# A GRU cell and a FitzHugh-Nagumo RK4 step on eight cores: VectorE's order in stage 2 rearranged, half by half

## Chip, cores, metric

The kernel runs on all 8 cores of one Trainium2 chip. The batch of 64 is cut into 8 parts of 8, one for each core; the cores never talk to one another. The metric is device microseconds of the slowest core, from the first to the last instruction and what lies around them. Times in this text are microseconds (us), unless marked ns.

## What is computed

Two recurrent layers over 64 time steps, each added to its input. The first is a GRU cell with 512 features; the second is a network of 512 FitzHugh-Nagumo oscillators, integrated with one classical Runge-Kutta step (four stages) for each time step, driven by the output of the first.

```python
def cell(h, x):                                   # layer 1, h starts as cond
    gi = x @ W_ih + b_ih
    gh = h @ W_hh + b_hh
    r = sigmoid(i_r + h_r)
    z = sigmoid(i_z + h_z)
    n = tanh(i_n + r * h_n)
    h_new = (1.0 - z) * n + z * h
x = x + hs                                        # its output drives layer 2

def _derivative(q, p, drive, coupling, bias):     # layer 2, q and p start as cond
    dq = q - q ** 3 / 3.0 - p + drive + tanh(q) @ coupling.T + bias
    dp = EPSILON * (q + ALPHA - BETA * p)
# RK4: dq1..dq4 from q, q + DT/2*dq1, q + DT/2*dq2, q + DT*dq3
q_next = clip(q + DT / 6.0 * (dq1 + 2 * dq2 + 2 * dq3 + dq4), -20, 20)
x = x + q_trace
```

## The kernel before

Features lie on the partitions, in four blocks of 128 (KC = 4), and the 8 sequences of a core are the columns; a state is a 128x32 tile and half a state (two blocks) a 128x16 tile. Every float32 operand of TensorE is split into a high and a low float16 part, and products are taken as high times high, high times low and low times high.

A time step t has four Runge-Kutta stages, numbered n = 4t + s with s from 0 to 3. The stage of the change is s = 2, whose result is the q that stage 3 starts from. The work of one stage goes round four engines:

- ScalarE (`tanh`, lines 434 to 443) takes q of a half as soon as VectorE has it and writes its tanh twice: the high part in float16 into `mov` (line 442, semaphore `th_done`) and the whole in float32 into `t32` (line 443, `t32_done`; the trace calls the tile t). It does half 0, then half 1.
- VectorE (`low_tanh`, line 703) subtracts the one from the other for each half, which is the low part of `mov` (`tl_done`).
- TensorE (`stage`, lines 280 to 305) does 32 matmuls of 128x32. The first 16 use the low part of the coupling weights: 8 wait for `th_done` of half 0, 8 for `th_done` of half 1. The last 16 use the high part of the weights: the first 4 wait for `tl_done` of half 0, the next 4 for `tl_done` of half 1, then `cur_sum` tells that output half 0 is ready; the last 8 wait for nothing more and end with `cur_sum` of output half 1.
- VectorE meanwhile forms the cubic term (`square`, line 717, tile sq; `cubic`, tile v) and `base` (`add_base`), and then, for each half, `add_low` (tile part: the low columns of the PSUM bank times a constant plus base; waits for `cur_sum`) and `next_q` (the high columns of the bank plus part; it waits for its own half's `part_done`). Most of these go through the helper `stt` at line 623.

GpSimd adds up the slow terms (`lin` for the stages, `zs` for the recovery variable), forms the GRU's candidate input, and adds x and h (`residual`, line 540, tile x, released by `h_done`), which VectorE's `drive` (tile E) reads.

The GRU of the next time step is woven in. On TensorE the order of a time step is: stage 0, reset sums, stage 1, update sums, stage 2, stage 3, candidate sums, and stage 0 of the next. Each of the three GRU blocks has 32 matmuls of 128x32. Between stage 2 and stage 3 there is none, except that in 12 of the time steps a row of the later input projection stands there (`late_input_row`, line 250, 12 matmuls of 128x256 at line 231). On VectorE, `keep` (line 670, tile zd = update gate times (h - n); it waits for the gate from ScalarE) and `new_h` (line 676, tile h = zd + n) stand among the instructions behind stage 2. `h_done` then releases ScalarE's `high_h` (line 395, behind the four tanh of stage 3 in its queue), VectorE's `low_h` and through them the candidate sums.

Every engine's order is written out by hand and runs in order; no planner moves anything. An engine whose next instruction waits holds all behind it. VectorE's list for a time step is at lines 803 to 877; that of stage 2 and of what follows:

```python
add_low(n + 2, 0)
add_term(t, 3, 3)
add_low(n + 2, 1)
next_q(n + 2, 0)
keep(t + 1)
next_q(n + 2, 1)
new_h(t + 1)
square(n + 3)
low_tanh(n + 3, 0)
cubic(n + 3)
low_tanh(n + 3, 1)
low_h(t + 2)
add_base(t, 3)
drive(t + 1)
add_low(n + 3, 0)
```

`add_term(t, 3, 3)` adds the third q to the linear term of stage 3 (tile lin), which `add_base(t, 3)` reads.

Of the kernel before, what the change touches and what calls it, by code (L numbers as in the profile page):

```python
# [49 lines left out]
def gru_fhn(nc, x, cond, w_ih, w_hh, vecs_in, coupling, out):  # L50
# [39 lines left out]
    def term(s, i):  # L90

        return TIMES[s] * (H[s][i] - (H[0][0] if i == 0 else 0))
# [12 lines left out]
    with ctx:  # L105
# [75 lines left out]
        def flat(t):  # L181
            return t[:, :, :].rearrange("p k b -> p (k b)")
# [438 lines left out]
        def _(dve):  # L621
            def stt(o, a, k, b, op0=ALU.mult, op1=ALU.add):
                return nc.vector.scalar_tensor_tensor(out=o, in0=a, scalar=k, in1=b, op0=op0, op1=op1)  # L623

            def axpy(o, a, k, b):

                return stt(flat(o), flat(a), k, flat(b))

            def columns(b, part, n=KC, first=0):

                return b[:, first * SLOT:(first + n) * SLOT].rearrange("p (k c) -> p k c", c=SLOT)[:, :, (HI, LO)[part]]
# [9 lines left out]
            def reset_low(g):  # L641

                dve.wait_ge(rn_sum, g + 1)
                stt(r0[:, :, :], columns(rn_b, 1), GRU_INV, gate_cols(ROW_R, KC, g)).then_inc(r0_done, 1)

            def reset_high(g):

                dve.wait_ge(r0_done, g + 1)
                stt(r1[:, :, :], columns(rn_b, 0), GRU_INV, r0[:, :, :]).then_inc(r1_done, 1)

            def state_side_low(g):

                stt(hn0[:, :, :], columns(rn_b, 1, KC, KC), GRU_INV, hn_bias[:, :, :]).then_inc(hn0_done, 1)

            def state_side_high(g):
                dve.wait_ge(hn0_done, g + 1)
                stt(hn1[:, :, :], columns(rn_b, 0, KC, KC), GRU_INV, hn0[:, :, :]).then_inc(hn1_done, 1)

            def update_low(g):
                dve.wait_ge(z_sum, g + 1)  # L660
                stt(z0[:, :, :], columns(z_b, 1), GRU_INV, gate_cols(ROW_Z, KC, g)).then_inc(z0_done, 1)

            def update_high(g):
                dve.wait_ge(z0_done, g + 1)
                stt(z1[:, :, :], columns(z_b, 0), GRU_INV, z0[:, :, :]).then_inc(z1_done, 1)

            def keep(g):
                dve.wait_ge(zg_done, g + 1)
                dve.wait_ge(hmn_done, g + 1)
                nc.vector.tensor_tensor(flat(zd), flat(zg), flat(hmn), ALU.mult).then_inc(zd_done, 1)  # L670

            def new_h(g):
                dve.wait_ge(zd_done, g + 1)
                if g > 0:
                    dve.wait_ge(x1_done, g)
                nc.vector.tensor_tensor(flat(h), flat(zd), flat(n_gate), ALU.add).then_inc(h_done, 1)
# [13 lines left out]
            def add_term(t, s, i):  # L690

                if i == 0:
                    first = (None, w1, w1x2, w1d3)[s]
                    dve.wait_ge((None, w1_done, w1x2_done, w1d3_done)[s], t + 1)
                    axpy(lin[s], z, term(s, 0), first).then_inc(lin_done[s], 1)
                else:
                    dve.wait_ge(lin_done[s], (s + 1) * t + i)
                    axpy(lin[s], q[i - 1], term(s, i), lin[s]).then_inc(lin_done[s], 1)

            def low_tanh(n, hf):  # L700
                k0, k1 = HALVES[hf]
                dve.wait_ge(t32_done, 2 * n + hf + 1)
                nc.vector.tensor_tensor(mov[n % 2][:, k0:k1, LO], t32[:, k0:k1, :], mov[n % 2][:, k0:k1, HI],  # L703
                                        ALU.subtract).then_inc(tl_done, 1)

            def clip_q(t):

                dve.wait_ge(q_done, 8 * t)
                nc.vector.tensor_scalar(flat(q[0]), flat(qraw), -CLAMP, CLAMP, ALU.max, ALU.min).then_inc(clip_done, 1)

            def square(n):
                s = n % 4
                if s == 0:
                    dve.wait_ge(clip_done, n // 4 + 1)
                else:
                    dve.wait_ge(q_done, 2 * n)
                nc.vector.tensor_tensor(flat(sq), flat(q[s]), flat(q[s]), ALU.mult).then_inc(sq_done, 1)  # L717

            def cubic(n):

                s = n % 4
                dve.wait_ge(sq_done, n + 1)
                stt(flat(v), flat(sq), LINEAR[s] / CUBE[s], flat(q[s]), ALU.subtract, ALU.mult).then_inc(v_done, 1)

            def add_base(t, s):
                n = 4 * t + s
                dve.wait_ge(v_done, n + 1)
                if s == 0:
                    dve.wait_ge(w1_done, t + 1)
                else:  # L730
                    dve.wait_ge(lin_done[s], (s + 1) * (t + 1))
                axpy(base, v, -CUBE[s], lin[s]).then_inc(base_done, 1)

            def add_low(n, hf):
                k0, k1 = HALVES[hf]
                if hf == 0 and n % 4 == 0:
                    dve.wait_ge(base_done, n + 1)
                dve.wait_ge(cur_sum, 2 * n + hf + 1)
                if hf == 0 and n % 4 > 0:
                    dve.wait_ge(base_done, n + 1)  # L740
                stt(part[:, k0:k1, :], columns(cur[n % 2][hf], 1, k1 - k0), C_OUT[n % 4], base[:, k0:k1, :]).then_inc(part_done, 1)

            def next_q(n, hf):
                k0, k1 = HALVES[hf]
                o = q[n % 4 + 1] if n % 4 < 3 else qraw
                dve.wait_ge(part_done, 2 * n + hf + 1)
                stt(o[:, k0:k1, :], columns(cur[n % 2][hf], 0, k1 - k0), C_OUT[n % 4], part[:, k0:k1, :]).then_inc(q_done, 1)
# [55 lines left out]
            for t in range(T):  # L803
                more = t + 1 < T
                n = 4 * t

                if t > 0:
                    clip_q(t)
                low_tanh(n, 0)
                square(n)  # L810
                low_tanh(n, 1)
                cubic(n)
                add_base(t, 0)
                add_term(t, 1, 0)
                add_low(n, 0)
                add_low(n, 1)
                next_q(n, 0)
                next_q(n, 1)
                add_term(t, 1, 1)

                square(n + 1)
                low_tanh(n + 1, 0)
                cubic(n + 1)
                low_tanh(n + 1, 1)
                add_base(t, 1)
                if more:
                    if t + 1 == HALF_T:
                        dve.wait_ge(gi_done, 7 + MG)
                    reset_low(t + 1)
                    state_side_low(t + 1)  # L830
                    reset_high(t + 1)
                add_low(n + 1, 0)
                if more:
                    state_side_high(t + 1)
                add_low(n + 1, 1)
                next_q(n + 1, 0)
                next_q(n + 1, 1)
                add_term(t, 2, 2)

                square(n + 2)  # L840
                low_tanh(n + 2, 0)
                cubic(n + 2)
                low_tanh(n + 2, 1)
                if t + 1 == STEPS:
                    dve.wait_ge(gi_done, 7)
                if more:
                    update_low(t + 1)
                add_base(t, 2)
                if more:
                    update_high(t + 1)  # L850
                add_low(n + 2, 0)
                add_term(t, 3, 3)
                add_low(n + 2, 1)
                next_q(n + 2, 0)
                if more:
                    keep(t + 1)
                next_q(n + 2, 1)

                if more:
                    new_h(t + 1)  # L860
                square(n + 3)
                low_tanh(n + 3, 0)
                cubic(n + 3)
                low_tanh(n + 3, 1)
                if t + 2 < T:
                    low_h(t + 2)
                add_base(t, 3)
                if more:
                    drive(t + 1)
                add_low(n + 3, 0)  # L870
                if more:
                    next_z(t + 1)
                add_low(n + 3, 1)
                next_q(n + 3, 0)
                next_q(n + 3, 1)
                if more:
                    first_sum(t + 1)
# [35 lines left out]
```

## Time and profile before

| what | us |
|---|---|
| median of 3 runs (lowest, highest) | 469.49 (469.24, 473.42) |
| the profiled execution's own time | 470.11 |
| its span, core 0, the slowest | 468.2 |
| spans of the other cores | 463.3 to 467.5 |
| TensorE busy, core 0 | 413.1 (88%) |
| VectorE busy, core 0 | 430.4 (92%) |
| ScalarE busy, core 0 | 295.7 (63%) |
| GpSimd busy, core 0 | 222.5 (48%) |

The span runs from the first to the last instruction of the slowest core; its own time has 1.9 us more. Matmuls and the small VectorE instructions are pipelined: the next one may start before the one ahead has ended, so a busy share is no measure of how many more would fit. In the rows below a start is counted from the start of the span.

### The profile page before, as it was taken

The page shows a single profiled execution, that of the slowest core. Times are in us where ns is not written, and L with a number is a line of the kernel's source. Part 1 is how long each engine was busy: PE and PEld are TensorE (multiplying, and loading weights), DVE is VectorE, ACT ScalarE, POOL GpSimd, SP SyncE. Part 2 cuts the span into 40 slices and gives each one's busy share as a digit, 9 for nine tenths or more (in the row PEclk, how much of TensorE's full clock was granted, in tenths as well). Part 3 has the DMA queues.
Part 4 walks back from the last instruction along what each step waited for, and adds up shares of the span by engine and source line. Part 5 has one row for each costly group of instructions (what it writes and reads, how often), then busy time and mean ns, then how long its engine had stood idle before and what let it go on. Part 6 is the DMA issues. An engine that isn't in the chain of part 4 may idle for free.

```text
span 468.2 us, 37349 instructions; the slowest of 8 cores (463.3 to 468.2 us)
## 1 busy us (share of the span) xinstructions
PE 413.1 (88%) x14672; PEld 401.9 (86%) x14672; DVE 430.4 (92%) x3429; ACT 295.7 (63%) x2043; POOL 222.5 (48%) x914
## 2 busy tenths in 40 slices
PE   0779988999999999999998998889988899888894
PEld 0669888999999999999998988889988889888894
DVE  2667999999999999999999999999999999999996
ACT  3774656666666666666666666666666666666663
POOL 0002665544554455445445555455545555455553
PEclk9988799999999999999999899999999999999996
DMA  7980000000000000000000000000000000000000
GB/s 143 321 259 2 6 5 2 4 15 1 2 1 5 7 1 1 1 13 1 1 1 3 15 1 1 1 13 1 1 2 0 13 1 1 1 13 1 1 1 13
DMA packets 5839, 10.27 MB, mean 22 GB/s; under 512 B 896, under 2 KB 1920, under 8 KB 5760
## 3 DMA queue, kind: packets, MB, share of 16 engines
q1 hardware_dynamic: 5760, 9.47, 7.1%
q14 instruction: 60, 0.49, 0.4%
q8 instruction: 19, 0.31, 0.3%
HBM read 8.42 MB, written 1.05 MB: 20 GB/s over the span
## 4 chain that ended last, share of the span: by engine, by line
PE 78%; DVE 12%; ACT 3%; issue 3%; DMA 2%; SPq 1%; POOL 0%; POOLq 0%
PE cur L287 42%; PE rn_b L261 10%; PE rn_b L263 10%; PE x_b L231 6%; PE z_b L261 4%; PE z_b L263 4%; DVE part L623 3%; ACT mov L442 3%; DVE q L623 3%; DMA wih_raw<-in_w_ih 2%; DVE mov L703 2%; DVE lin L623 1%; PE cur L231 1%; DVE wih_lo L623 1%; DVE base L623 1%
## 5 line engine op out<-in xcount | busy, mean ns | idle before, releaser
L287 PE MATMUL cur<-mov,cpl_lo 128*128 128x32 f16 x4096 | 143.6, 177 | 33.0 <-ACT mov L442 33.0
L287 PEld LDWEIGHTS cur<-mov,cpl_lo 128*128 128x128 f16 x4096 | 122.6, 96 | 39.0 <-ACT mov L442 38.4
L287 PE MATMUL cur<-mov,cpl_hi 128*128 128x32 f16 x4096 | 147.0, 177 | 1.0 <-DVE mov L703 1.0
L287 PEld LDWEIGHTS cur<-mov,cpl_hi 128*128 128x128 f16 x4096 | 125.8, 96 | 1.7 <-DVE mov L703 1.4
L261 PE MATMUL rn_b<-hmov,whh_lo 128*128 128x32 f16 x2048 | 118.5, 176 | 0.0
L263 PE MATMUL rn_b<-hmov,whh_hi 128*128 128x32 f16 x2048 | 118.5, 176 | 0.0
L442 ACT ACTIVATE mov<-q 128x16 f16<-128x16 f32 x384 | 79.6, 207 | 55.1 <-DVE q L623 55.1
L261 PEld LDWEIGHTS rn_b<-hmov,whh_lo 128*128 128x128 f16 x2048 | 108.5, 96 | 0.0
L263 PEld LDWEIGHTS rn_b<-hmov,whh_hi 128*128 128x128 f16 x2048 | 108.3, 95 | 0.0
L703 DVE TENSOR_TENSOR mov<-t,mov 128x16 f16<-128x16 f32 x512 | 91.5, 179 | 5.4
L623 DVE SCALAR_TENSOR_TENSOR part<-cur,base 128x16 f32<-128x16 f32 x512 | 86.4, 174 | 10.1 <-PE cur L287 9.5
L527 POOL TENSOR_TENSOR zs<-zs,zterm 128x32 f32<-128x32 f32 x192 | 48.6, 253 | 67.0 <-ACT zterm L391 66.9
L443 ACT ACTIVATE t<-q 128x16 f32<-128x16 f32 x384 | 76.5, 199 | 0.0
L261 PE MATMUL z_b<-hmov,whh_lo 128*128 128x32 f16 x1024 | 60.1, 177 | 1.1 <-DVE whh_lo L623 0.8
L263 PE MATMUL z_b<-hmov,whh_hi 128*128 128x32 f16 x1024 | 60.0, 177 | 0.0
L623 DVE SCALAR_TENSOR_TENSOR q<-cur,part 128x16 f32<-128x16 f32 x384 | 58.8, 169 | 0.0
L442 ACT ACTIVATE mov<-qraw 128x16 f16<-128x16 f32 x128 | 26.6, 208 | 50.4 <-DVE qraw L623 50.4
L261 PEld LDWEIGHTS z_b<-hmov,whh_lo 128*128 128x128 f16 x1024 | 54.6, 96 | 1.7 <-DVE whh_lo L623 1.3
L263 PEld LDWEIGHTS z_b<-hmov,whh_hi 128*128 128x128 f16 x1024 | 54.6, 96 | 0.0
L527 POOL TENSOR_TENSOR lin<-lin,lin_term 128x32 f32<-128x32 f32 x192 | 48.2, 251 | 9.7 <-DVE hn L623 0.4
L623 DVE SCALAR_TENSOR_TENSOR v<-sq,q 128x32 f32<-128x32 f32 x256 | 51.4, 201 | 0.0
L717 DVE TENSOR_TENSOR sq<-q 128x32 f32<-128x32 f32 x256 | 50.8, 198 | 0.0
(80 smaller groups left out, 812.7 us busy)
## 6 DMA issues: line engine op xcount, KB each, us to landing
wih_raw<-in_w_ih SPq DMA_DIRECT2D x12, 256.0 KB, 8.7
whh_raw<-in_w_hh SPq DMA_DIRECT2D x12, 256.0 KB, 9.4
xr<-in_x SPq DMA_DIRECT2D x2, 512.0 KB, 9.9
cpl_raw<-in_coupling SPq DMA_DIRECT2D x4, 256.0 KB, 11.5
out<-y SPq DMA_DIRECT2D x8, 128.0 KB, 2.1
vecs<-in_vecs SPq DMA_DIRECT2D x1, 14.0 KB, 2.0
h<-in_cond SPq DMA_DIRECT2D x1, 16.0 KB, 7.4
```

Source lines behind the costliest of these rows:

```text
L231: last = nc.tensor.matmul(out_cols, wp, xp, start=start and k == e == 0, stop=False, skip_group_check=True)
L261: nc.tensor.matmul(slot[:, WITH_LOW_WEIGHTS], whh[1][:, k, m * P:(m + 1) * P], hmov[:, k, WITH_LOW_WEIGHTS], start=first and i == k == 0, ...
L263: last = nc.tensor.matmul(slot[:, WITH_HIGH_WEIGHTS], whh[0][:, k, m * P:(m + 1) * P], hmov[:, k, WITH_HIGH_WEIGHTS], start=False, stop=Fa ...
L287: return nc.tensor.matmul(slot[:, cols], wp[:, k, m * P:(m + 1) * P], t[:, k, cols], start=start, stop=False, skip_group_check=True)
L442: nc.scalar.activation(mov[n % 2][:, k0:k1, HI], src[:, k0:k1, :], ACT.Tanh).then_inc(th_done, 1)
L443: nc.scalar.activation(t32[:, k0:k1, :], src[:, k0:k1, :], ACT.Tanh).then_inc(t32_done, 1)
L527: return nc.gpsimd.tensor_tensor(flat(o), flat(a), flat(b), op)
L623: return nc.vector.scalar_tensor_tensor(out=o, in0=a, scalar=k, in1=b, op0=op0, op1=op1)
L703: nc.vector.tensor_tensor(mov[n % 2][:, k0:k1, LO], t32[:, k0:k1, :], mov[n % 2][:, k0:k1, HI], ALU.subtract).then_inc(tl_done, 1)
L717: nc.vector.tensor_tensor(flat(sq), flat(q[s]), flat(q[s]), ALU.mult).then_inc(sq_done, 1)
```

## The change

In VectorE's list for stage 2 the two instructions of half 0 come first, then those of half 1, and `keep`, `square`, `new_h` and the linear term follow in this order. No instruction is added, removed or resized; no wait is added or removed; the lists of the other engines stay as they are.

```diff
                 add_low(n + 2, 0)
+                next_q(n + 2, 0)
+                add_low(n + 2, 1)
+                next_q(n + 2, 1)
+                if more:
+                    keep(t + 1)
+                square(n + 3)
+                if more:
+                    new_h(t + 1)
                 add_term(t, 3, 3)
-                add_low(n + 2, 1)
-                next_q(n + 2, 0)
-                if more:
-                    keep(t + 1)
-                next_q(n + 2, 1)
-
-                if more:
-                    new_h(t + 1)
-                square(n + 3)
                 low_tanh(n + 3, 0)
                 cubic(n + 3)
                 low_tanh(n + 3, 1)
```

## Rows read from the trace of the kernel before

**Rows 1.** The page: chain that ended last by engine; costliest groups, TensorE's low-weight matmuls.

```profile
PE 78%; DVE 12%; ACT 3%; issue 3%; DMA 2%; SPq 1%; POOL 0%; POOLq 0%
...
L287 PE MATMUL cur<-mov,cpl_lo 128*128 128x32 f16 x4096 | 143.6, 177 | 33.0 <-ACT mov L442 33.0
```

**Rows 2.** Chain of waits, 392.0 to 393.8 us: start, us, what.

```profile
392.83 0.98 PE cur L287 x30
```

**Rows 3.** Timeline of VectorE, same stretch: start, us, engine line op out<-in shapes.

```profile
391.72 0.26 DVE L623 SCALAR_TENSOR_TENSOR base<-v,lin 128x32 f32<-128x32 f32 x1
...
392.09 0.17 DVE L623 SCALAR_TENSOR_TENSOR part<-cur,base 128x16 f32<-128x16 f32 x1
392.18 0.18 DVE L623 SCALAR_TENSOR_TENSOR lin<-q,lin 128x32 f32<-128x32 f32 x1
392.28 0.17 DVE L623 SCALAR_TENSOR_TENSOR part<-cur,base 128x16 f32<-128x16 f32 x1
392.37 0.17 DVE L623 SCALAR_TENSOR_TENSOR q<-cur,part 128x16 f32<-128x16 f32 x1
392.45 0.18 DVE L670 TENSOR_TENSOR zd<-zg,hmn 128x32 f32<-128x32 f32 x1
392.55 0.17 DVE L623 SCALAR_TENSOR_TENSOR q<-cur,part 128x16 f32<-128x16 f32 x1
392.66 0.19 DVE L676 TENSOR_TENSOR h<-zd,n_gate 128x32 f32<-128x32 f32 x1
392.77 0.18 DVE L717 TENSOR_TENSOR sq<-q 128x32 f32<-128x32 f32 x1
392.92 0.18 DVE L703 TENSOR_TENSOR mov<-t,mov 128x16 f16<-128x16 f32 x1
393.01 0.25 DVE L623 SCALAR_TENSOR_TENSOR v<-sq,q 128x32 f32<-128x32 f32 x1
393.18 0.16 DVE L703 TENSOR_TENSOR mov<-t,mov 128x16 f16<-128x16 f32 x1
...
393.37 0.18 DVE L623 SCALAR_TENSOR_TENSOR base<-v,lin 128x32 f32<-128x32 f32 x1
...
393.70 0.17 DVE L623 SCALAR_TENSOR_TENSOR part<-cur,base 128x16 f32<-128x16 f32 x1
```

**Rows 4.** Timeline of ScalarE, same stretch.

```profile
392.56 0.21 ACT L442 ACTIVATE mov<-q 128x16 f16<-128x16 f32 x1 [0.21 <-DVE q L623]
392.69 0.20 ACT L443 ACTIVATE t<-q 128x16 f32<-128x16 f32 x1
392.79 0.20 ACT L442 ACTIVATE mov<-q 128x16 f16<-128x16 f32 x1
```

**Rows 5.** Timeline of GpSimd, same stretch.

```profile
391.69 0.25 POOL L527 TENSOR_TENSOR zs<-zs,zterm 128x32 f32<-128x32 f32 x1 [0.20 <-ACT zterm L391]
...
392.93 0.28 POOL L540 TENSOR_TENSOR x<-xr,h 128x32 f32<-128x32 f32 x1 [0.78 <-DVE h L676]
```

**Rows 6.** Timeline of TensorE, two short windows at 393.35 and 393.52 us.

```profile
393.26 0.25 PE L287 MATMUL cur<-mov,cpl_hi 128*128 128x32 f16 x4
...
393.40 0.32 PE L287 MATMUL cur<-mov,cpl_hi 128*128 128x32 f16 x6
```

**Rows 7.** Timeline of VectorE, 314.2 to 327.5 us: a time step with a late gate.

```profile
314.31 0.17 DVE L623 SCALAR_TENSOR_TENSOR part<-cur,base 128x16 f32<-128x16 f32 x1
...
315.51 0.16 DVE L703 TENSOR_TENSOR mov<-t,mov 128x16 f16<-128x16 f32 x1
...
316.04 0.17 DVE L623 SCALAR_TENSOR_TENSOR part<-cur,base 128x16 f32<-128x16 f32 x1
...
320.89 0.17 DVE L623 SCALAR_TENSOR_TENSOR part<-cur,base 128x16 f32<-128x16 f32 x1
...
327.36 0.17 DVE L623 SCALAR_TENSOR_TENSOR part<-cur,base 128x16 f32<-128x16 f32 x1
```

**Rows 8.** Line 231 from 46 us on: engine op xcount, ns min/median/max, first and last start.

```profile
L231 PE MATMUL x_b<-xhi,wih_hi x48: 269/272/273, 94.2 to 242.8; 128*128 128x256 f16 x48
```

**Rows 9.** Timeline of VectorE, 201.5 to 203.9 us: a time step with such a row.

```profile
203.69 0.17 DVE L623 SCALAR_TENSOR_TENSOR part<-cur,base 128x16 f32<-128x16 f32 x1 [0.47 <-PE cur L287]
```

More of the change, by code:

```diff
@@ L851, in _ @@
                 add_low(n + 2, 0)
-                add_term(t, 3, 3)
+                next_q(n + 2, 0)
                 add_low(n + 2, 1)
-                next_q(n + 2, 0)
+                next_q(n + 2, 1)
                 if more:
                     keep(t + 1)
-                next_q(n + 2, 1)
+                square(n + 3)
                 if more:
                     new_h(t + 1)
-                square(n + 3)
+                add_term(t, 3, 3)
                 low_tanh(n + 3, 0)
```

## Prediction

> **What bounds the kernel now.** First the page: the chain that ended last lies on TensorE for 78%, and TensorE's one large idle time, 33.0 us in all, stands ahead of the low-weight matmuls and ends with ScalarE's high tanh [rows 1]. That is one gap in each time step, between stage 2 and stage 3, where TensorE has nothing else. Then the chain of waits of one time step: from 392.83 on it runs through stage 3's matmuls for 0.98 us without leaving TensorE [rows 2]. So whatever delays stage 3's matmuls delays the step; what TensorE does behind them follows without a pause. Last the timelines of the four engines between stage 2 and stage 3. I count from T = 392.09, the start of stage 2's first low part, which itself waits for TensorE.
>
> VectorE before [rows 3], starts from T: part of half 0 at 0, lin 0.09, part of half 1 0.19, q of half 0 0.28, zd 0.36, q of half 1 0.46, h 0.57, sq 0.68, low tanh of half 0 0.83, v 0.92, low tanh of half 1 1.09, which ends at 1.25. ScalarE [rows 4]: high tanh of half 0 from 0.47 to 0.68 (it starts 0.02 after q ends), that of half 1 from 0.70. TensorE starts stage 3 at 0.74 [rows 2], 0.06 after that tanh ended. The high weights begin at 1.17, but behind the first four there is a break: the fifth starts at 1.31 (393.40) [rows 6], 0.06 after the low tanh of half 1 ended. The four start 0.025 apart (the group's 0.25 less one matmul's 0.177 [rows 1], over three pitches), so that the fifth could have started at 1.27. So two things bind: the first tanh at the front, and, 0.04 later than needed, the second low tanh. The latter ends last, and VectorE's queue sets it.
>
> That lateness in the second low tanh is not caught up again can be seen in one step in which the update gate came late. There this instruction starts at 1.20 (315.51 less 314.31) instead of 1.09, stage 3's low part at 1.73 instead of 1.61, and the next step's T comes after 6.58 instead of the 6.47 of the step behind it [rows 3, 7]: 0.11 late at the tanh, 0.11 late at the end.
>
> **What VectorE costs.** From the rows: an instruction that depends on nothing recent starts 0.08 to 0.11 after the one ahead, long before that one has ended; one that needs the result ahead starts 0.03 after that has ended (zd ends at 0.54, h starts at 0.57) [rows 3]. A 128x16 instruction lasts 0.17. So a dependent neighbour costs 0.20 where an independent one costs 0.09. The order before never has such neighbours among part and q; the new one has two pairs.
>
> **The new order, step by step**, from the same T, with the pitches of [rows 3]:
> - part of half 0 at 0, ends 0.17; q of half 0 at 0.20 (before 0.28), ends 0.37.
> - part of half 1 at 0.29 (0.19 before; its PSUM half was there), ends 0.46; q of half 1 at 0.49 (0.46), ends 0.66.
> - zd at 0.58, ends 0.76. The gate it waits for was in time for 0.36, so this wait costs nothing.
> - sq needs q of half 1: 0.69. h needs zd: 0.79, ends 0.98 (0.57 and 0.76 before).
> - lin at 0.90. It used to fill the slot between the two parts for nothing; now it stands ahead of the low tanh.
> - low tanh of half 0 at 1.00, ends 1.18 (0.83 and 1.01 before).
> - v at 1.09. Its length is the one unknown. GpSimd's x starts 0.27 after h starts [rows 3, 5], so now at 1.06. Before, v began 0.08 after x and lasted 0.25; base at 391.72, which began 0.03 after zs, lasted 0.26; the same shape elsewhere lasts 0.18 [rows 3, 5]. v would now begin 0.03 after x. Its bounds are 0.18 and 0.26; I take 0.26, since base had just this offset. It ends at 1.35.
> - low tanh of half 1 starts 0.08 before v ends, as before (1.09 against 1.26): 1.27, ends 1.43, against 1.25.
>
> ScalarE: high tanh of half 0 0.39 to 0.60 (0.08 earlier), its float32 twin from 0.52, high tanh of half 1 0.68 to 0.89 (0.02 earlier, as q of half 1 is not earlier); both float32 tanhs end by 0.98, so no low tanh waits for ScalarE: VectorE's own queue is what is late.
>
> TensorE: stage 3 could start at 0.66 (0.08 gained). Eight matmuls later, at 0.87, it waits for the second tanh until 0.95. The first high-weight matmul, due at 1.15, waits for the first low tanh until 1.24; four later it waits for the second one until 1.43 + 0.06 = 1.49. Before, this matmul started at 1.31. The gain of 0.08 at the front is lost in these waits, and 0.18 is added.
>
> What follows shifts with it. Stage 3's low part came 0.30 after that matmul (1.61 less 1.31) and would come at 1.79; VectorE reaches it, with low_h, base and E at about 0.10 each behind 1.27 and one of them lengthened by 0.07, at about 1.74, so TensorE still sets it. high_h on ScalarE would wait for h until about 1.01, and low_h stands behind the second low tanh anyway; the candidate sums that need it start only behind stage 3. GpSimd's x comes 0.22 later and ends by 1.34, ahead of E at about 1.6. No transfer is moved: SP's queue only stores finished blocks, and nothing here issues a DMA.
>
> **The sum.** 64 steps have 63 such stages with a GRU behind them (h of the first step is made ahead of the loop). In 12 of them (48 matmuls of the first kind, four to a row [rows 8]) the late input row fills TensorE between stages 2 and 3, and VectorE then sits idle for 0.47 before stage 3's low part [rows 9]; 0.18 disappears in that. 51 steps remain: 51 x 0.18 = 9.2 us. The profiled execution took 470.11, which makes 479.3; it lay 0.6 above the median of the runs shown, so on the median 469.49 it is 478.7.
>
> **A rule that speaks against this.** The Trainium skill, VectorE: DVE Perf Modes, section The DRAIN you can't avoid, says that the next instruction starts only when the pipeline has emptied, unless nothing holds it, and that a semaphore behind each instruction of a chain cost nothing over one behind the last. Here nothing holds an independent one: q starts at 392.37, while the part ahead of it lasts from 392.28 to 392.45 [rows 3]. By the sentence on the semaphore the two pairs would cost nothing, which is the second rival below; by zd and h, of which h starts 0.03 after zd's end [rows 3], they cost 0.11 each.
>
> **The rivals.**
> 1. *v is not lengthened.* If v starts a little ahead of x instead of 0.03 after it, it lasts 0.18, and the second low tanh starts at 1.20 and ends at 1.36, 0.11 late: 51 x 0.11 = 5.6, so 475.1. For it: the offset of 0.03 is small against the errors of eight added pitches. Against it: base at that offset. Chance 0.22.
> 2. *Dependent neighbours cost nothing.* Then q of half 0 comes at 0.09, part of half 1 still at 0.19, q of half 1 at 0.28, zd 0.37, sq 0.47, h 0.58, lin 0.69, the low tanhs at 0.79 and, behind a lengthened v, 1.06: 0.03 earlier than before, 51 x 0.03 = 1.5, so 468.0, within what can be told from no change. Against it: zd to h. Chance 0.10. The Trainium skill's sentence on the semaphore, in the section named above, is this case.
> 3. *The front decides: faster.* The place is TensorE's first wait of stage 3. If the low tanhs kept pace, the whole stage would start 0.08 earlier with the tanh of half 0: 51 x 0.08 = 4.1, so 465.4. It decides only if the second low tanh ends by 1.17, and the second high tanh by 0.82. For it: the 33.0 us of idle time end with that tanh [rows 1]. Against it: eight VectorE instructions lie between T and the first low tanh in both orders, and the new one adds two stalls. Chance 0.04.
> 4. *More than the sum.* If VectorE is also late at stage 3's low part (base and E both lengthened by 0.07, with a longer pitch between), another 0.05 a step: 51 x 0.23 = 11.7, so 481.2. Chance 0.10.
>
> My forecast has 0.54. The likeliest case and rivals 1 and 4 all lie on the slower side. The range reaches from rival 1, with an error of 0.03 a step, to rival 4: 473.8 to 482.0. A measurement of this kernel can tell about 1% (4.7 us) from no change; slower by more than that are my forecast, rival 4 and most of rival 1 (475.1 is just over 474.2): 0.82. Within 1%: rival 2 and the rest of rival 1, 0.14. Faster: 0.04.
>
> **What would show it.** In the profile after: q of half 0 at about 0.20 from T, q of half 1 at 0.49; h at 0.79; the second low tanh ending at about 1.43; TensorE's idle time ahead of the low-weight matmuls smaller by 0.08 a step and new breaks inside stage 3; steps of about 6.65 instead of 6.47, while steps with a late input row keep theirs. It is wrong if q of half 0 starts less than 0.17 after its part, if v is 0.18 long, or if the second low tanh ends before 1.3.

## The result and the profile after

The changed kernel takes 484.31 us (median; lowest 483.77, highest 485.58), the kernel before took 470.0 beside it. The ratio is 1.0305, with a 95% interval of 1.0271 to 1.0339: slower by 14.3 us, where 9.2 were forecast. The direction and the place were as predicted; the time lies 2.3 us above the upper end of the range.

First the page of the changed kernel, the lines that answer to [rows 1]:

```profile
PE 84%; DVE 7%; ACT 3%; issue 2%; DMA 2%; SPq 1%; POOL 0%; POOLq 0%
...
L287 PE MATMUL cur<-mov,cpl_lo 128*128 128x32 f16 x4096 | 149.8, 180 | 29.4 <-ACT mov L442 29.4
```

The one large gap of TensorE has become smaller (29.4 us where it was 33.0), and the chain lies on TensorE even more than before, yet the kernel is slower. So the time went into what TensorE does behind the gap. Its matmuls now last 180 ns on average where they lasted 177, which is the first sign that something other than a wait has changed.

VectorE's timeline between stage 2 and stage 3 of the changed kernel, for one time step; it answers to [rows 3], and T is now 383.38:

```profile
383.38 0.17 DVE L623 SCALAR_TENSOR_TENSOR part<-cur,base 128x16 f32<-128x16 f32 x1
383.59 0.17 DVE L623 SCALAR_TENSOR_TENSOR q<-cur,part 128x16 f32<-128x16 f32 x1
383.68 0.17 DVE L623 SCALAR_TENSOR_TENSOR part<-cur,base 128x16 f32<-128x16 f32 x1
383.88 0.17 DVE L623 SCALAR_TENSOR_TENSOR q<-cur,part 128x16 f32<-128x16 f32 x1
383.97 0.18 DVE L670 TENSOR_TENSOR zd<-zg,hmn 128x32 f32<-128x32 f32 x1
384.09 0.19 DVE L717 TENSOR_TENSOR sq<-q 128x32 f32<-128x32 f32 x1
384.20 0.18 DVE L676 TENSOR_TENSOR h<-zd,n_gate 128x32 f32<-128x32 f32 x1
384.30 0.18 DVE L623 SCALAR_TENSOR_TENSOR lin<-q,lin 128x32 f32<-128x32 f32 x1
384.40 0.17 DVE L703 TENSOR_TENSOR mov<-t,mov 128x16 f16<-128x16 f32 x1
384.49 0.18 DVE L623 SCALAR_TENSOR_TENSOR v<-sq,q 128x32 f32<-128x32 f32 x1
384.59 0.23 DVE L703 TENSOR_TENSOR mov<-t,mov 128x16 f16<-128x16 f32 x1
...
385.18 0.17 DVE L623 SCALAR_TENSOR_TENSOR part<-cur,base 128x16 f32<-128x16 f32 x1
```

Counted from T: q of half 0 at 0.21, q of half 1 at 0.50, h at 0.82, the first low tanh at 1.02, the second from 1.21 to 1.44, stage 3's low part at 1.80. Predicted were 0.20, 0.49, 0.79, 1.00, an end at 1.43, and 1.79. Each of the two pairs costs 0.20 or 0.21 where independent neighbours lie 0.09 apart. One thing is otherwise: v lasts 0.18, not 0.26, so the second low tanh starts at 1.21 where 1.27 was predicted; but it lasts 0.23 instead of 0.16 and ends where it was predicted. GpSimd's x, which answers to [rows 5], is lengthened as well (0.32 against 0.28):

```profile
384.46 0.32 POOL L540 TENSOR_TENSOR x<-xr,h 128x32 f32<-128x32 f32 x1 [1.09 <-DVE h L676]
```

TensorE's timeline in short windows: first the start of stage 3 in the kernel before, then the changed kernel's, and then two rows of the same stage that answer to [rows 6]:

```profile
392.83 0.19 PE L287 MATMUL cur<-mov,cpl_lo 128*128 128x32 f16 x1 [0.60 <-ACT mov L442]
```

```profile
384.07 0.19 PE L287 MATMUL cur<-mov,cpl_lo 128*128 128x32 f16 x1 [0.53 <-ACT mov L442]
...
384.63 0.26 PE L287 MATMUL cur<-mov,cpl_hi 128*128 128x32 f16 x4
...
384.88 0.36 PE L287 MATMUL cur<-mov,cpl_hi 128*128 128x32 f16 x8
```

Stage 3 starts at 0.69 from T (0.74 before, 0.66 predicted), so the gap shrinks by 0.06 and not by 0.08. The first high-weight matmul starts at 1.25 (1.17 before), the fifth at 1.50 (1.31): the break behind the first four has grown from 0.065 between two starts to 0.16. It ends 0.06 after the second low tanh, as before. So far the forecast: 0.18 to 0.19 in each of the 51 steps, 9.2 to 9.7 us.

The other 4.6 to 5.1 us show when whole steps are measured. T of three successive steps (the rows of the first low part):

```profile
363.03 0.17 DVE L623 SCALAR_TENSOR_TENSOR part<-cur,base 128x16 f32<-128x16 f32 x1
...
369.68 0.17 DVE L623 SCALAR_TENSOR_TENSOR part<-cur,base 128x16 f32<-128x16 f32 x1
...
376.53 0.17 DVE L623 SCALAR_TENSOR_TENSOR part<-cur,base 128x16 f32<-128x16 f32 x1
```

The first step takes 6.65, which is 6.47 and 0.18. The second takes 6.85, with the same times between stage 2 and stage 3. The busy times by stretch (duration, then each engine with its count of instructions, then TensorE's granted clock) tell what is different:

```profile
363.00:366.40 3.40, 2.88 (x102) 2.67 (x99) 3.23 (x27) 2.28 (x17) 1.13 (x5) 1.00 0.00 0
366.40:369.80 3.40, 3.40 (x137) 3.32 (x133) 3.34 (x29) 2.15 (x17) 2.33 (x11) 1.00 0.00 0
369.80:373.00 3.20, 2.66 (x94) 2.52 (x93) 3.05 (x26) 2.13 (x16) 1.04 (x4) 1.00 0.00 0
373.00:376.40 3.40, 3.40 (x134) 3.40 (x131) 3.31 (x28) 2.11 (x16) 2.32 (x11) 0.50 0.13 41
```

In the second half of the second step the granted clock is 0.50, TensorE's lower level of 1.2 GHz; before it stood the stretch with the breaks of stage 3, and after it the clock is full again. What that costs can be read from the update sums alone, 32 equal matmuls in each step (the tile z_b, in the two steps):

```profile
363.00:369.60 6.60, 0.95 (x32) 0.87 (x32) 0.28 (x2) 1.00 0.00 0
...
369.70:376.50 6.80, 1.01 (x32) 0.93 (x32) 0.36 (x2) 0.75 0.06 20
```

0.95 and 1.01 us: 0.06 more for 32 matmuls at the lower level, of which 0.01 is the longer end of the last one (188 ns instead of 176). About four such blocks lie in the slow half of a step: 4 x 0.05 = 0.2, the difference between 6.65 and 6.85. Half the clock costs so little because these 32-column matmuls follow each other every 25.0 ns at the full level and every 26.6 at the lower one (first to last start of the 32, over 31 pitches). The Trainium skill, TensorE: Matmul & The Clock Gate, section Wait — 56ns, not 53.3ns?, has a start-to-start floor of about 25 ns for 32 columns, and N / 1.2 GHz when the array is cold, which by estimate makes 26.7 for 32 columns. The trace agrees.

Of core 0's 51 step intervals without a late input row, 36 are longer than 6.8 in the changed kernel; in the kernel before, where a normal step is 6.47, 5 were (the first four among them in both). 31 x 0.19 = 5.9 us on this core, which in the profiled execution (485.58) lost 1.3 more than the median. On the other cores it is 29 to 40 steps more. The medians over the dies, before and after:

```profile
die 0 (median of its cores): 465.6 us, clock 0.983
die 1 (median of its cores): 465.2 us, clock 0.985
```

```profile
die 0 (median of its cores): 482.9 us, clock 0.818
die 1 (median of its cores): 480.8 us, clock 0.848
```

Not all of these low means is the level of 0.50. The four cores of die 0 were also granted 0.81 for 99 to 144 us each in this execution; the cores of die 1 were not, and their median span grew by 15.6 all the same, so 0.81 is not what made the kernel slower. What it costs can be seen on core 0, in a step without a late input row at 0.81, one with such a row at 0.81, and one with a row at 1.00:

```profile
129.80:136.50 6.70, 6.17 (x233) 5.97 (x230) 6.49 (x55) 4.34 (x31) 3.48 (x15) 0.81 0.00 0
136.50:143.70 7.20, 7.20 (x242) 6.93 (x238) 6.46 (x53) 4.82 (x32) 3.42 (x15) 0.81 0.00 1
...
192.20:199.20 7.00, 7.00 (x242) 6.85 (x238) 6.50 (x54) 4.77 (x33) 3.43 (x14) 1.00 0.00 1
```

From T to T these are 6.66, 7.22 and 6.97. At 0.81 the 32-column matmuls still follow each other every 25.0 ns, and the step is as short as at 1.00; the 256-column matmuls of the row follow every 130 ns instead of 109, and the step is 0.25 longer. At 1.00 a step with a row takes 6.95 to 6.97, as before (6.95): such steps keep their time, as predicted. Seven on core 0 did not, and its twelve together grew by about 2 us.

### The profile page after: what moved, and what is told of

Its sections match the earlier page's. It is cut to its first block, busy times and chain, and to the rows that moved or that the text cites. A ratio compares the mean times of both kernels' runs of the same rounds, so it can differ in the third digit from the quotient of the medians.

```text
span 483.8 us, 37349 instructions; the slowest of 8 cores (479.4 to 483.8 us)
## 1 busy us (share of the span) xinstructions
PE 433.6 (90%) x14672; PEld 416.1 (86%) x14672; DVE 439.7 (91%) x3429; ACT 306.6 (63%) x2043; POOL 228.0 (47%) x914
## 4 chain that ended last, share of the span: by engine, by line
PE 84%; DVE 7%; ACT 3%; issue 2%; DMA 2%; SPq 1%; POOL 0%; POOLq 0%
PE cur L287 46%; PE rn_b L261 10%; PE rn_b L263 10%; PE x_b L231 6%; PE z_b L261 5%; PE z_b L263 5%; ACT mov L442 3%; DVE part L623 2%; DVE q L623 2%; DMA wih_raw<-in_w_ih 2%; PE cur L231 1%; DVE mov L703 1%; DVE wih_lo L623 1%; DVE whh_lo L623 1%; SPq L215 0%
## 5 line engine op out<-in xcount | busy, mean ns | idle before, releaser
L287 PE MATMUL cur<-mov,cpl_lo 128*128 128x32 f16 x4096 | 149.8, 180 | 29.4 <-ACT mov L442 29.4
L287 PEld LDWEIGHTS cur<-mov,cpl_lo 128*128 128x128 f16 x4096 | 127.5, 98 | 36.8 <-ACT mov L442 34.9
L287 PE MATMUL cur<-mov,cpl_hi 128*128 128x32 f16 x4096 | 154.7, 180 | 0.9 <-DVE mov L703 0.9
L287 PEld LDWEIGHTS cur<-mov,cpl_hi 128*128 128x128 f16 x4096 | 128.2, 98 | 5.9 <-DVE mov L703 1.3
L261 PE MATMUL rn_b<-hmov,whh_lo 128*128 128x32 f16 x2048 | 120.6, 179 | 0.0
L263 PE MATMUL rn_b<-hmov,whh_hi 128*128 128x32 f16 x2048 | 120.6, 179 | 0.0
L263 PEld LDWEIGHTS rn_b<-hmov,whh_hi 128*128 128x128 f16 x2048 | 110.3, 98 | 0.0
L703 DVE TENSOR_TENSOR mov<-t,mov 128x16 f16<-128x16 f32 x512 | 94.4, 184 | 6.4
L623 DVE SCALAR_TENSOR_TENSOR part<-cur,base 128x16 f32<-128x16 f32 x512 | 86.5, 173 | 10.6 <-PE cur L287 7.8
L527 POOL TENSOR_TENSOR zs<-zs,zterm 128x32 f32<-128x32 f32 x192 | 50.8, 265 | 59.1 <-ACT zterm L391 55.4
L442 ACT ACTIVATE mov<-qraw 128x16 f16<-128x16 f32 x128 | 26.6, 208 | 52.7 <-DVE qraw L623 52.7
L540 POOL TENSOR_TENSOR x<-xr,h 128x32 f32<-128x32 f32 x64 | 20.9, 327 | 69.5 <-DVE h L676 69.5
```

Source lines behind the costliest of these rows:

```text
L261: nc.tensor.matmul(slot[:, WITH_LOW_WEIGHTS], whh[1][:, k, m * P:(m + 1) * P], hmov[:, k, WITH_LOW_WEIGHTS], start=first and i == k == 0, ...
L263: last = nc.tensor.matmul(slot[:, WITH_HIGH_WEIGHTS], whh[0][:, k, m * P:(m + 1) * P], hmov[:, k, WITH_HIGH_WEIGHTS], start=False, stop=Fa ...
L287: return nc.tensor.matmul(slot[:, cols], wp[:, k, m * P:(m + 1) * P], t[:, k, cols], start=start, stop=False, skip_group_check=True)
L442: nc.scalar.activation(mov[n % 2][:, k0:k1, HI], src[:, k0:k1, :], ACT.Tanh).then_inc(th_done, 1)
L527: return nc.gpsimd.tensor_tensor(flat(o), flat(a), flat(b), op)
L540: nc.gpsimd.tensor_tensor(x1[t % 2][:, :, :], x_cols(t), h[:, :, :], ALU.add).then_inc(x1_done, 1)
```

## Experiments

Theory A: VectorE's queue makes the second low tanh late, by the two stalls and by the linear term that now stands ahead of it, and each hundredth of that goes into the step; the breaks that this makes in TensorE's work then bring the lower clock, which costs the rest. The rivals differ from case to case and stand in the expectations. Each ratio is to the kernel before, on the same chip in the same runs.

**e1: the changed order, the gap filled.** And **e2**, the same filling in the order before, as its control.

```diff
+    FILL = 24
...
+            def filler():
+                for i in range(FILL):
+                    nc.tensor.matmul(x_b[1][:, 384:416], whh[i % 2][:, i % KC, 0:P], xhi[:, 0, i % KC, 0:32],
+                                     start=True, stop=False, skip_group_check=True)
...
                 stage(n + 2, turned)
+                if filled:
+                    filler()
```

> The changed order, with 24 matmuls of 128x32 put on TensorE between stage 2 and stage 3 where no late input row stands; their result goes to unused columns of a PSUM bank and is read by nobody, so nothing of the computation changes. Theory A (the queue of VectorE costs 0.18 to 0.19 a step, and the other 5 to 7 us are TensorE at its lower clock level, which came with the longer breaks): stage 3's fifth high-weight matmul stays at about 1.50 from T, the stretches at granted clock 0.5 mostly go, steps without a late row take 6.66 throughout, and the time is about 479.5. Theory B (the other 5 to 7 us have a cause that the breaks have nothing to do with, and the granted clock is only seen beside it): steps of 6.84 stay, the time stays at about 484.

> The order before, with the same 24 matmuls between stage 2 and stage 3; nothing of the computation changes. Control for the run of the changed order with them. Theory A: the granted clock of before was already near 1, so there is little to win: 469 to 470, steps of 6.47. Theory B: the same, 470. If the 24 matmuls delayed stage 3 by themselves, both would be wrong, and the steps would be longer than 6.47.

e1 takes 478.96 us, ratio 1.0224 (1.0195 to 1.0252), where the change alone had 1.0305. Its steps, and the clock over them (core 6, T and stretches as above):

```profile
352.26 0.17 DVE L631 SCALAR_TENSOR_TENSOR part<-cur,base 128x16 f32<-128x16 f32 x1
...
358.91 0.17 DVE L631 SCALAR_TENSOR_TENSOR part<-cur,base 128x16 f32<-128x16 f32 x1
...
365.56 0.17 DVE L631 SCALAR_TENSOR_TENSOR part<-cur,base 128x16 f32<-128x16 f32 x1
```

```profile
352.50:355.90 3.40, 3.40 (x126) 3.25 (x123) 3.29 (x28) 2.23 (x17) 1.38 (x6) 1.00 0.02 5
355.90:359.30 3.40, 3.40 (x142) 3.40 (x139) 3.32 (x29) 2.14 (x15) 2.07 (x10) 1.00 0.00 0
...
362.70:366.10 3.40, 3.40 (x142) 3.40 (x139) 3.29 (x29) 2.26 (x17) 1.92 (x9) 1.00 0.00 0
```

On this core every step from 272 us on is 6.63 to 6.67 and none 6.85: work that computes nothing made the kernel 3.7 us faster (14.3 less 10.6, each against its own kernel before), with VectorE's order left alone. The cores of die 1, which had no stretch at 0.81 in either kernel, show it without that: their 63 step intervals add up to 431 to 433 us in the changed kernel and to 426 to 428 in e1. The clock was therefore a cost of its own. What remains, 10.6, is the 9.2 to 9.7 of VectorE's order and about 1 of the filler itself, which lengthened some steps of the first half to 6.71 to 6.77. Every second step of e1 still has the break of 0.16 inside stage 3 and keeps its clock, so that break by itself, that often, does not bring the lower level.

e2 did not come out as either theory said: 474.78, ratio 1.0143 (1.0107 to 1.0180). From 270 us on every second step stays at 6.47; the others take 6.65, since stage 3 starts there only at 0.99 from T (core 7, T at 369.63):

```profile
370.62 0.57 PE L288 MATMUL cur<-mov,cpl_lo 128*128 128x32 f16 x16 [0.24 <-ACT mov L450]
```

Those are the steps in which TensorE's loop over two time steps turns, with its register and semaphore work, between the filler and stage 3; in the kernel before the turn lay in the empty gap. That it is the turn was argued from the place alone. In e1 the same late start does no harm, because stage 3's fifth high-weight matmul is at 1.50 there in either kind of step. So the filler is no cure for the kernel before, and e1 shows the clock's share with that reservation.

**e8: the order before, with the second low tanh made late by other means.** This takes the new order out and leaves the lateness in; `idle_work` multiplies `drive_bias` by itself into a tile of its own.

```diff
                 cubic(n + 3)
+                for i in range(2):
+                    idle_work(i, t)
                 low_tanh(n + 3, 1)
```

> The order before, with two 128x32 multiplications of constants into tiles that nobody reads, put ahead of the second low tanh of stage 3 in every step; the result is the same. They delay that low tanh by 0.2 and nothing else of the stage. Theory A (lateness of the second low tanh is the whole mechanism, and the lower clock follows from the breaks that it makes in stage 3): the low tanh ends at about 1.45, stage 3's low part comes at about 1.80, stretches at granted clock 0.5 appear in many steps, and the time is 482 to 487, as with the change. Rival (the clock fell for another reason of the changed order, for instance the wait in the low-weight half): the lateness costs 51 x 0.20 = 10 us, 478 to 480, and the granted clock stays at 0.97 or more.

487.24 us, ratio 1.0376 (1.0351 to 1.0401). VectorE's timeline (core 0, T at 371.74):

```profile
372.83 0.28 DVE L754 TENSOR_TENSOR idle<-drive_bias 128x32 f32<-128x32 f32 x2
373.03 0.16 DVE L705 TENSOR_TENSOR mov<-t,mov 128x16 f16<-128x16 f32 x1
...
373.58 0.17 DVE L625 SCALAR_TENSOR_TENSOR part<-cur,base 128x16 f32<-128x16 f32 x1
```

The low tanh ends at 1.45, stage 3's low part comes at 1.84, steps take 6.67 or 6.86, and the granted clock falls:

```profile
die 0 (median of its cores): 480.4 us, clock 0.918
die 1 (median of its cores): 480.2 us, clock 0.922
```

51 x 0.20 = 10.2 us would be the lateness; the kernel lost 17.5, its profiled execution (485.25, no stretch at 0.81) 15.5. In that one 24 to 38 of a core's 51 steps are longer than 6.8, where 4 or 5 were. So the new order is not needed for the loss, nor for the lower clock: a late second low tanh, with all that stands behind it on VectorE, suffices for both.

**e3: the linear term back between the first low part and its q.**

```diff
                 add_low(n + 2, 0)
+                add_term(t, 3, 3)
                 next_q(n + 2, 0)
...
-                add_term(t, 3, 3)
                 low_tanh(n + 3, 0)
```

> The changed order, but the linear term stands between the low part and q of half 0, where it fills the first stall. Theory A: h at about 0.81 from T as in the changed kernel, the low tanhs 0.10 earlier, the second one ending at about 1.36 (0.11 later than before the change): 51 x 0.11 = 5.6 us from VectorE, so 475.6 with the clock of before, and up to 481 if the clock stays low. Rival (the two neighbouring pairs alone are the cost, the linear term's place costs nothing): the second low tanh ends at 1.44 again and the time stays at 484.

470.44 us, ratio 1.0038 (1.0017 to 1.0060): this one move gives back nearly all of the 14.3. VectorE (core 5, T at 372.57):

```profile
373.38 0.18 DVE L676 TENSOR_TENSOR h<-zd,n_gate 128x32 f32<-128x32 f32 x1
...
373.57 0.18 DVE L623 SCALAR_TENSOR_TENSOR v<-sq,q 128x32 f32<-128x32 f32 x1
373.67 0.17 DVE L703 TENSOR_TENSOR mov<-t,mov 128x16 f16<-128x16 f32 x1
373.86 0.19 DVE L623 SCALAR_TENSOR_TENSOR hmov<-h,hmov 128x32 f16<-128x32 f32 x1
```

```profile
373.60 0.23 ACT L395 ACTIVATE hmov<-h 128x32 f16<-128x32 f32 x1
```

h comes at 0.81 as in the changed kernel, so the two q are as late as there (the linear term now fills the first stall, at no cost), but the low tanhs move up by 0.10, and the second is no longer lengthened: it ends at 1.27, 0.17 earlier. My expectation of 1.36 had it collide with x; what is held up instead is low_h, 0.19 behind it, which starts 0.03 after ScalarE's high part of h has ended. Steps take 6.52, the low clock does not appear (die medians 0.982 and 0.985), and the rival, that the linear term's place is free, is out.

**e4: the two pairs taken apart, the linear term left ahead of the low tanhs.**

```diff
                 add_low(n + 2, 0)
-                next_q(n + 2, 0)
                 add_low(n + 2, 1)
+                next_q(n + 2, 0)
                 next_q(n + 2, 1)
```

> The changed order, but both low parts come first and then both q, so that no q stands right behind its own low part; all behind them as in the changed kernel. Theory A: q of half 0 at about 0.27, q of half 1 at 0.39, h at 0.70, the second low tanh ending at 1.25 to 1.33, 0 to 0.08 later than before the change: 470 to 474 with the clock of before, up to 479 if it stays low. Rival (the place of the linear term and of h, not the neighbouring pairs, is the cost): the second low tanh ends at 1.40 or later, 478 to 484.

472.02 us, ratio 1.0079 (1.0049 to 1.0109). The second low tanh (core 5, T at 366.86):

```profile
367.97 0.23 DVE L703 TENSOR_TENSOR mov<-t,mov 128x16 f16<-128x16 f32 x1
```

It ends at 1.33 to 1.34 and steps take 6.55, at the upper end of what theory A gave; the low clock does not appear (die medians 0.987 and 0.981). Together e3 and e4 say that neither the stalls nor the linear term alone make the loss; each alone leaves 0.02 to 0.08 of lateness, and only the sum of both, with the collision with x at its end, makes 0.19 and brings the clock down.

**e5: the linear term behind the second low tanh.**

```diff
-                add_term(t, 3, 3)
                 low_tanh(n + 3, 0)
                 cubic(n + 3)
                 low_tanh(n + 3, 1)
+                add_term(t, 3, 3)
```

> The changed order, but the linear term stands behind the second low tanh, just ahead of low_h. Theory A (what counts is when the second low tanh ends, and behind it when VectorE reaches stage 3's low part): the low tanh ends at 1.27 from T, 0.17 earlier than in the changed kernel, so stage 3's fifth high-weight matmul comes at 1.33; but low_h, base and E move back by the linear term's 0.10, so that stage 3's low part, with 1.80, comes no earlier than in the changed kernel, now because of VectorE. TensorE has the candidate sums to do meanwhile, so only a part of this shows: steps of 6.52 to 6.65, 470 to 478. Rival (the linear term costs only by standing ahead of the low tanh): steps of 6.50, 470.

485.06 us, ratio 1.0323 (1.0297 to 1.0348), slower than both theories had it. VectorE and TensorE (core 0, T at 372.26):

```profile
373.37 0.17 DVE L703 TENSOR_TENSOR mov<-t,mov 128x16 f16<-128x16 f32 x1
373.45 0.25 DVE L623 SCALAR_TENSOR_TENSOR lin<-q,lin 128x32 f32<-128x32 f32 x1
...
374.13 0.17 DVE L623 SCALAR_TENSOR_TENSOR part<-cur,base 128x16 f32<-128x16 f32 x1
```

```profile
374.69 0.18 PE L263 MATMUL rn_b<-hmov,whh_hi 128*128 128x32 f16 x1
374.86 0.19 PE L287 MATMUL cur<-mov,cpl_lo 128*128 128x32 f16 x1
```

The low tanh is in time, as in e3. But the linear term now meets x and lasts 0.25, low_h, base and E queue behind it, and stage 3's low part comes at 1.87, later than in the changed kernel. The candidate sums end before q of stage 3 has come round, and TensorE starts stage 0 only 0.17 after the last of them, where one matmul follows the other every 0.025; steps take 6.69. The clock falls here too, but less often: behind 379 us seven steps of this core take 6.86 to 6.88 at a mean of 0.75, while much of its low mean (0.898) is a stretch at 0.81 up to 182 us. So the second low tanh is only the first of two points that VectorE's list has to meet; the cover of the candidate sums is short, and the prediction had used it as if it were ample.

**e12: q of half 0 ahead of the low part of half 1, both stalls filled.** The edit is against the kernel before.

```diff
                 add_low(n + 2, 0)
                 add_term(t, 3, 3)
-                add_low(n + 2, 1)
                 next_q(n + 2, 0)
+                add_low(n + 2, 1)
                 if more:
                     keep(t + 1)
                 next_q(n + 2, 1)
```

> The order before with one exchange: q of half 0 goes ahead of the low part of half 1. The linear term fills the stall behind the first low part, keep the one behind the second, and everything else stands where it stood. Theory A (the front gains, but the second low tanh decides): TensorE starts stage 3 at 0.69 instead of 0.74 from T, waits for the second high tanh at 0.97, the second low tanh ends at 1.25 as before, steps of 6.47 to 6.49: 469 to 471, no difference. Rival (the front decides, rival 3 of the prediction): steps of 6.42, 2.5 us less, 467.

469.94 us against 469.63, ratio 0.9997 (0.9979 to 1.0015). TensorE's start of stage 3, and VectorE's second low tanh (core 1, T at 371.14):

```profile
371.83 0.66 PE L287 MATMUL cur<-mov,cpl_lo 128*128 128x32 f16 x16 [0.54 <-ACT mov L442]
```

```profile
372.23 0.16 DVE L703 TENSOR_TENSOR mov<-t,mov 128x16 f16<-128x16 f32 x1
```

Stage 3 starts at 0.69 instead of 0.74, the second low tanh ends at 1.25 as before, and steps take 6.47: no difference. This is rival 3 of the prediction, tried by itself, and it is out.

**e11: the tail of the change alone**, again against the kernel before.

```diff
                 next_q(n + 2, 0)
+                next_q(n + 2, 1)
                 if more:
                     keep(t + 1)
-                next_q(n + 2, 1)
+                square(n + 3)
                 if more:
                     new_h(t + 1)
-                square(n + 3)
```

> The order before with the tail of the change alone: both low parts with the linear term between them as before, both q, then keep, square and h in the order of the change. No low part has its q right behind it except in half 1, where q follows 0.2 later. Theory A (only what comes late at the second low tanh costs): h starts at 0.71 instead of 0.57, so GpSimd's x comes at 0.98, behind the start of v, v lasts 0.18, and the second low tanh starts at 1.04 and ends at 1.20 instead of 1.25; steps of 6.43 to 6.47: 467.5 to 469.5, at most slightly faster than before. Rival (the later h costs, through x, the high part of h and E): steps of 6.50 or more, 471 or more.

470.02 against 469.63, ratio 1.0009 (0.9994 to 1.0024). h comes at 0.71, 0.14 later than before, and nothing is lost; the later x lengthens the second low tanh (1.04 to 1.26) instead of v, so nothing is gained either.

**e10: an attempt at a faster version**, against the kernel before (VectorE, then ScalarE).

```diff
                 square(n + 2)
+                add_term(t, 3, 3)
                 low_tanh(n + 2, 0)
...
                 add_low(n + 2, 0)
-                add_term(t, 3, 3)
                 add_low(n + 2, 1)
                 next_q(n + 2, 0)
+                next_q(n + 2, 1)
                 if more:
                     keep(t + 1)
-                next_q(n + 2, 1)
+                square(n + 3)
                 if more:
                     new_h(t + 1)
-                square(n + 3)
-                low_tanh(n + 3, 0)
                 cubic(n + 3)
+                low_tanh(n + 3, 0)
                 low_tanh(n + 3, 1)
...
-                    nc.scalar.activation(t32[:, k0:k1, :], src[:, k0:k1, :], ACT.Tanh).then_inc(t32_done, 1)
+                    if s < 3:
+                        nc.scalar.activation(t32[:, k0:k1, :], src[:, k0:k1, :], ACT.Tanh).then_inc(t32_done, 1)
+                if s == 3:
+                    for k0, k1 in HALVES:
+                        nc.scalar.activation(t32[:, k0:k1, :], src[:, k0:k1, :], ACT.Tanh).then_inc(t32_done, 1)
```

> A version that applies what the runs showed: the linear term moves to the front of stage 2, where VectorE waits for ScalarE anyway; behind stage 2 come both low parts, both q, keep, square, h, cubic and then the two low tanhs; and ScalarE does both high tanhs of stage 3 ahead of the two float32 ones. Theory A: the second high tanh ends 0.1 earlier, the second low tanh ends at 1.19 to 1.22 instead of 1.25, the fifth high-weight matmul comes at 1.26 instead of 1.31: 51 x 0.05 = 2.5 us less than before the change, about 466 to 467.5. Rival (before the change the first high tanh sets the stage, which is not moved here): no difference from before.

472.69 us, ratio 1.0061 (1.0036 to 1.0085). The float32 tanh of half 0 now ends at 0.94 instead of 0.79, so the first low tanh waits until 0.97; the second starts at 1.08, meets x and ends at 1.30. It was not faster, and no version that I ran beats the kernel before.

## Why the prediction was wrong in size

- **What bounds the kernel** held. The second low tanh sets stage 3, and a front that starts earlier brings nothing (e12).
- **The order on VectorE** held to 0.03 at every instruction up to the start of v, with the two stalls and the linear term as costs. The length of v did not hold: it lasted 0.18, which the prediction had named as a sign of being wrong, although it began just 0.03 after x, as reckoned. That the second low tanh nevertheless ended at 1.44 for 1.43 is luck: it was lengthened by 0.07 itself, which neither the forecast nor rival 1 had. The two errors cancelled.
- **The sum from VectorE's side** held, with that luck in it: 0.18 a step forecast, 0.18 to 0.19 measured, 9.2 to 9.7 us over 51 steps. TensorE's gain at the front was 0.06 and not 0.08, which changed nothing, as it is lost in the waits behind.
- **The step that failed** is the sentence "What follows shifts with it". I took for granted that TensorE's matmuls behind stage 3 keep their pace, so that a break of 0.18 costs 0.18. In 31 more steps than before (core 0; 29 to 40 on the others) TensorE spent the half behind the breaks at granted clock 0.50, at 26.6 ns a matmul instead of 25.0, 0.19 a step. The sum had no term for this. Filling the gap took that away (e1), and lateness by another route brought it (e8). Rival 4 was to cover more than the sum, but allowed 0.05 a step, on VectorE, and so the range ended too low.
- **Rival 2**, that dependent neighbours cost nothing, is out: the two pairs cost 0.20 and 0.21. The sentence of the Trainium skill that I put beside it (VectorE: DVE Perf Modes, section The DRAIN you can't avoid) compares two chains of copies in which each one waits for the pipeline to empty; it was I who carried it over to a dependent pair against an independent one.

For breaks this short there is a passage in the Trainium skill, TensorE: Matmul & The Clock Gate, section A second HAM failure mode: psum-queue depth-cycling: in another kernel TensorE idles briefly but often between groups of matmuls, and its clock swings between the two levels. The trace agrees: from 90 to 470 us core 0's longest break lasts 0.55 us here, and the granted clock swings between 1.00 and 0.50 step by step. The kernel before, whose longest break is no shorter (0.60), held its clock in nearly all steps, so it is not the longest break alone that decides; what does was not settled by these runs.

## What to carry to other kernels

Bringing a result forward in an in-order queue pays only if the stall that it makes is filled and the last consumer's producer is not pushed back: look for what ends last, not for what starts first, and then for the next point behind it (e5). An instruction that fills a stall for nothing becomes a cost wherever it stands ahead of the critical one. And when TensorE is the bound, a new break can cost more than its length, as the granted clock may fall with it: look at the clock by stretch, and reckon the matmuls behind the break at both levels.

## What was not expected of the hardware

- A second low tanh 0.18 to 0.20 us later, in a step of 6.47, took the granted clock to 0.50 for half of many steps (in the changed kernel of more than half of them), while one that was 0.02 or 0.07 later (e3, e4), or the gap of 0.60 us alone, left it at 1.00.
- At 0.50 the 32-column matmuls lost only about 7% (26.6 ns for 25.0), and at 0.81 nothing, where the 256-column ones lost a fifth (130 ns for 109).
- Matmuls that compute nothing (24 in the gap) made the changed kernel 3.7 us faster.
- When VectorE and GpSimd meet, either can be lengthened: GpSimd's x lasted 0.32 instead of 0.28 in the changed kernel, and on VectorE v (0.25 before), the low tanh (0.23) or the linear term (0.25 in e5) paid, by a few hundredths of a microsecond between their starts. The rule for who pays was not found.
